# A recurrent graph network on one core: eight batches side by side in the state buffer, and a convolution result written in order of time

## The chip, the cores and the metric

The kernel runs on one core of a Trainium2 chip. Time is device time in microseconds (us) from one launch of the whole program to its end. Engines: PE (TensorE, matmuls; PEld its weight loads), ACT (ScalarE), DVE (VectorE), POOL (GpSimd), SP (issues the DMAs). Each works through its own instructions strictly in order; semaphores make one wait for another.

## What is computed

`x` is [128 batches, 128 time steps (or nodes), 128 features]. Two graph layers, each with a residual and a layer norm around it:

```python
x = layernorm(x + L0(x, adj))        # two linear maps with batch norms over all batches and nodes
x = layernorm(x + L1(x, adj))

def L1(x, adj):
    h = relu(einsum('ts,bsh->bth', adj, x @ Wg0 + bg0))
    h = relu(einsum('ts,bsh->bth', adj, h @ Wg1 + bg1))
    for p in range(1, 5):                       # windows of p time steps
        nw = 128 // p
        wins = h[:, :nw*p].reshape(B*nw, p, H)
        last = lstm_last(Wih[p-1], Whh[p-1], bih[p-1], bhh[p-1], wins)   # p steps from zero
        h = h.at[:, arange(nw)*p + p - 1].set(last)
    return h
```

An LSTM step is `g = x_t @ Wih.T + h @ Whh.T + bias`, `i, f, gg, o = split(g)`, `c = sig(f)*c + sig(i)*tanh(gg)`, `h = sig(o)*tanh(c)`.

## The kernel before

Features lie on the 128 partitions, batches and time steps along the free axis. Phases A and B (up to about 150 us) make L0; this change leaves them alone. Phase C is L1, done for 8 groups of 16 batches, a group being four chunks of four batches (512 columns). PE's matmuls of phase C are, for each group and chunk `j`: `norm1` (a transpose into L1's input), `agg1`, `lin1`, `lin2`, `agg2` (the two graph convolutions, in fp32), then the recurrences, then `norm2` (a matmul with a scaled identity that turns the state back to time on partitions).

A recurrence unit is named by three digits, `psc`: window length p, step s, part c. For p = 1 a unit is one chunk (`110` to `113`, 512 columns); for p = 2, 3 and 4 it is eight batches (512, 336 and 256 columns; c is 0 or 1). The units with p = 1 and 2 are thread `x` of a group, those with p = 3 and 4 are thread `y` of the group before it, so that two groups are under way at once. A `+` behind a name is a unit of the last group, which has both halves in thread x. Its steps are:

- `input` and `hidden`, PE: three fp16 matmuls for each gate (high weights with high data, low with high, high with low). `input` reads the state as its moving operand, from `h0` for p = 1 and from `H` for p = 2 to 4; `hidden` reads `hst`, which is contiguous.
- `gates`, ACT: sigmoid or tanh out of PSUM into `gbuf` (or a third slot of it inside `z`), one instruction a gate; `tanh`, ACT: tanh of the cell.
- `c1` (first step), `fc`, `ig`, `cell`, `h`: elementwise, DVE or POOL.
- `hi`: the new hidden state as fp16 (ACT or DVE), and `lo`: what fp16 left out (DVE or POOL). They go to `H` for p = 1 and for the last step of a window, else to `hst`.

`H` holds a group's state as fp16 high and low parts. `BI` says how many batches lie side by side: with 4, the layout is four regions, each of 128 time steps by four batches, so four fp16 values (8 bytes) are adjacent, and a unit of eight batches reads two regions. `agg2`'s result has its columns in order batch, time; it goes to `h0` as it is, so the p = 1 units compute in order batch, time, and their `hi` and `lo` write H transposed (`batches`, L430): neighbouring elements of the instruction land 8 bytes apart. `hi` and `lo` of p = 2 to 4 write runs of four (`windows`, L423).

`norm2` loads H as the stationary operand, one batch at a time: 128 columns, `BI` elements apart.

In the trace `z` is the name of everything that lies in one large tensor (`h0`, `H`, `x1`, `xin`, `opA`, `opB`, gate slots), so `z` as an operand has to be told by line and shape: L813 is `hi` on ACT, L1021 `hi` on DVE, L1025 `lo` on DVE, L1106 `lo` on POOL, L825 ACT's part and L1052 DVE's part of `agg2`, L816 ACT's copy of `agg1`, L773 the gates.

What runs when is written out by hand: the strings `PE_FIRST/LOOP/LAST`, and the same for ACT, DVE and POOL, give each engine's order. LOOP is run for groups 1 to 6 (about 80.6 us each), FIRST before it and LAST behind it. `AWAY` says which engine does a step that has a choice (`"a"` ACT, `"p"` POOL, else DVE).

PE's waits for the steps above are these: `input` of `21c` waits for `lo` of both chunks `11(2c)` and `11(2c+1)`; the first `input` of thread x in a group waits, gate by gate, for `agg2`'s DVE part; `hidden` waits for `hi` and then `lo` of the step before; `lin1.0` waits for ACT's copy of `agg1.0`.

Of the kernel before, what the change touches and what calls it, by code (L numbers as in the profile page):

```python
# [92 lines left out]
def gate_no(u, q):  # L93
# [21 lines left out]
    input.320 hidden.320 lin2.3 agg2.2 input.321 agg2.3 hidden.321 input.110 input.111 input.112 input.330
    input.113 hidden.330 input.210 input.331 hidden.331 input.211 input.220 hidden.220 input.410 input.221
    hidden.221 input.411 input.420 hidden.420 input.310+ input.421 input.311+ input.320+ hidden.421 hidden.320+
    input.430 hidden.430 input.321+ hidden.321+ input.431 input.330+ hidden.431 hidden.330+ input.331+ hidden.331+
    input.440 hidden.440 input.410+ input.441 input.411+ input.420+ hidden.420+ hidden.441 input.421+ hidden.421+
# [3 lines left out]
    yT.0- yT.1- yT.2- yT.3- yT.0 apply1.1- agg1.0 agg1.1 yT.1 lin1.0 lin1.1 apply1.2- apply1.3- agg1.2 lin2.0
    lin2.1 yT.2 agg1.3 agg2.0 lin1.2 yT.3 gates.110.igo tanh.110 agg2.1 lin2.2 hi.110 lin2.3 agg2.2 gates.111.igo
    tanh.111 agg2.3 gates.112.igo gates.113.i tanh.112 gates.113.go tanh.113 hi.112 hi.113 gates.210.igo
    gates.211.i tanh.210 gates.211.go apply1.1 tanh.211 gates.220.figo tanh.220 gates.221.fig apply1.2 gates.221.o
    apply1.3 tanh.221"""
ACT_LOOP = """
    agg1.0 gates.310.i agg1.1 agg1.2 agg1.3 gates.310.g lin1.0 yT.0 gates.310.o yT.1 lin1.1 gates.311.i tanh.310
    gates.311.g lin1.2 gates.311.o tanh.311 hi.310 yT.2 hi.311 gates.320.figo tanh.320 gates.321.figo gates.330.f  # L130
    tanh.321 gates.330.i lin2.0 gates.330.go tanh.330 gates.331.f lin2.1 gates.331.ig yT.3 gates.331.o tanh.331
    gates.410.ig agg2.0 lin2.2 gates.410.o tanh.410 agg2.1 lin2.3 gates.411.igo tanh.411 gates.420.f agg2.2
    gates.420.igo agg2.3 apply1.1 gates.421.f tanh.420 gates.421.ig gates.110.ig gates.421.o gates.110.o tanh.110
    tanh.421 gates.430.figo hi.110 gates.111.i hi.421 gates.111.go tanh.430 gates.431.fi tanh.111 gates.431.g
    gates.112.ig gates.431.o gates.112.o gates.113.ig tanh.112 gates.113.o tanh.431 tanh.113 gates.440.f hi.112
    gates.440.igo hi.431 hi.113 gates.210.igo gates.441.fi tanh.210 gates.211.i gates.441.g gates.211.g gates.441.o
    tanh.440 gates.211.o tanh.211 hi.440 tanh.441 gates.220.fig hi.441 gates.220.o apply1.2 tanh.220 apply1.3
    gates.221.figo apply2.0 apply2.1 tanh.221"""
ACT_LAST = """
# [1019 lines left out]
```

## Time and profile before

| what | value |
|---|---|
| median of 3 runs | 820.07 us (819.66 to 820.73) |
| the profiled execution, its own time | 819.79 us |
| its span, first to last instruction | 818.0 us |
| busy: PE, DVE, ACT, POOL | 95%, 80%, 81%, 17% |
| mean granted TensorE clock | 0.99 |

How to read it: busy time of PE is modelled and a busy PE is not a PE at its peak, so the prediction goes by the starts of matmuls: where PE's matmuls follow each other without a wait, the distance of two starts is what one of them costs. On the other engines one instruction begins shortly before the last one ends.

### The profile page before, as it was taken

The page shows a single profiled execution, that of the slowest core. Times are in us where ns is not written, and L with a number is a line of the kernel's source. Part 1 is how long each engine was busy: PE and PEld are TensorE (multiplying, and loading weights), DVE is VectorE, ACT ScalarE, POOL GpSimd, SP SyncE. Part 2 cuts the span into 40 slices and gives each one's busy share as a digit, 9 for nine tenths or more (in the row PEclk, how much of TensorE's full clock was granted, in tenths as well). Part 3 has the DMA queues.
Part 4 walks back from the last instruction along what each step waited for, and adds up shares of the span by engine and source line. Part 5 has one row for each costly group of instructions (what it writes and reads, how often), then busy time and mean ns, then how long its engine had stood idle before and what let it go on. Part 6 is the DMA issues. An engine that isn't in the chain of part 4 may idle for free.

```text
span 818.0 us, 14774 instructions
## 1 busy us (share of the span) xinstructions
PE 776.2 (95%) x4999; PEld 511.7 (63%) x4999; DVE 655.5 (80%) x1632; ACT 663.1 (81%) x1352; POOL 135.6 (17%) x126
## 2 busy tenths in 40 slices
PE   8999999898999999999999999999999999999992
PEld 7776444473686568656855685568556856746782
DVE  3999977668587978797879787978797888588788
ACT  3777796488879887988898789878987998797784
POOL 0000000101112221222122212221122212112213
PEclk9999999999999999999999999999999999999996
DMA  7442000200000020002000200020002000000002
GB/s 242 117 118 74 1 0 0 77 27 26 27 2 1 2 103 1 2 11 94 1 1 17 87 2 1 28 78 1 1 26 78 1 1 26 26 2 1 1 2 103
DMA packets 16047, 28.83 MB, mean 35 GB/s; under 512 B 2288, under 2 KB 3440, under 8 KB 15728
## 3 DMA queue, kind: packets, MB, share of 16 engines
q1 hardware_dynamic: 15984, 28.02, 10.7%
q8 instruction: 36, 0.59, 0.3%
q14 instruction: 27, 0.22, 0.1%
HBM read 19.62 MB, written 8.39 MB: 34 GB/s over the span
## 4 chain that ended last, share of the span: by engine, by line
PE 51%; DVE 24%; ACT 17%; issue 4%; POOL 2%; SPq 1%; DMA 1%; POOLq 0%; DVEq 0%; ACTq 0%
PE ps L514 50%; ACT gbuf_x L773 4%; ACT gbuf_y L773 3%; DVE z L1025 3%; ACT z L813 2%; DVE lst_y L955 2%; DVE cell_x L993 2%; DVE z L1057 2%; PE ps L666 2%; DVE gbuf_x L1016 2%; POOL lmv_y L1090 1%; ACT z L773 1%; DVE cell_x L1009 1%; ACT gbuf_x L786 1%; ACT z L799 1%
## 5 line engine op out<-in xcount | busy, mean ns | idle before, releaser
L514 PE MATMUL ps<-z,W 128*128 128x256 f16 (+2 forms) x1872 | 322.3, 323 | 12.7 <-DVE z L1025 11.0
L514 PEld LDWEIGHTS ps<-z,W 128*128 128x128 f16 x1872 | 174.7, 97 | 139.5 <-DVE z L1025 15.5
L773 ACT ACTIVATE gbuf_y<-ps,gbias 128x256 f32<-128x256 f32 (+1 forms) x252 | 117.7, 511 | 17.1 <-PE ps L514 16.9
L773 ACT ACTIVATE gbuf_x<-ps,gbias 128x512 f32<-128x512 f32 (+2 forms) x194 | 118.8, 665 | 8.3 <-PE ps L514 7.9
L514 PE MATMUL ps<-hst_y,W 128*128 128x256 f16 (+1 forms) x840 | 117.0, 286 | 0.5
L773 ACT ACTIVATE z<-ps,gbias 128x256 f32<-128x256 f32 (+2 forms) x178 | 91.3, 576 | 18.7 <-PE ps L514 18.5
L514 PEld LDWEIGHTS ps<-hst_y,W 128*128 128x128 f16 x840 | 80.1, 97 | 25.8 <-DVE hst_y L1025 3.7
L514 PE MATMUL ps<-adj_t,z 128*128 128x128 f32 x512 | 65.9, 276 | 1.4 <-DVE z L984 0.7
L514 PEld LDWEIGHTS ps<-adj_t,z 128*128 128x128 f32 x512 | 61.7, 191 | 5.4 <-ACT gbuf_x L773 1.6
L514 PE MATMUL ps<-hst_x,W 128*128 128x512 f16 (+2 forms) x312 | 60.4, 343 | 0.0
L514 PE MATMUL ps<-z,hst_x 128*128 (+1 forms) x128 | 55.2, 593 | 1.7 <-ACT z L758 1.7
L514 PE MATMUL ps<-gbuf_y,hst_x 128*128 128x512 f16 x219 | 52.5, 379 | 1.8 <-DVE gbuf_y L854 1.8
L1090 POOL TENSOR_TENSOR lmv_x<-lmv_x,minus_half 128x8 f32<-128x8 f32 x16 | 26.4, 1652 | 139.4 <-DVE lmv_x L975 139.4
L758 ACT ACTIVATE z<-z,bn x64 | 45.2, 805 | 4.9 <-DVE bn L907 4.9
L1016 DVE SCALAR_TENSOR_TENSOR gbuf_x<-gbuf_x 128x512 f32<-128x512 f32 (+2 forms) x57 | 37.4, 657 | 11.3 <-ACT gbuf_x L786 11.3
L786 ACT ACTIVATE gbuf_x<-cell_x 128x512 f32<-128x512 f32 (+2 forms) x57 | 35.2, 617 | 13.4 <-DVE cell_x L1009 10.7
L728 ACT ACTIVATE z<-ps 128x1024 f32 (+1 forms) x32 | 32.8, 1024 | 16.2 <-PE ps L514 16.2
L514 PEld LDWEIGHTS ps<-hst_x,W 128*128 128x128 f16 x312 | 30.0, 98 | 24.7 <-DVE hst_x L1025 0.6
L514 PEld LDWEIGHTS ps<-z,hst_x 128*128 128x128 f32 x128 | 24.2, 190 | 32.3 <-issue 30.9
L799 ACT ACTIVATE z<-z,lmv_x 128x128 f32<-128x128 f32 x96 | 39.4, 492 | 3.3 <-DVE lmv_x L977 3.3
L873 DVE BATCH_NORM_STATS2 hst_y<-z (+1 forms) x64 | 41.0, 681 | 0.0
L1016 DVE SCALAR_TENSOR_TENSOR gbuf_y<-gbuf_y 128x256 f32<-128x256 f32 (+1 forms) x70 | 32.6, 466 | 9.6 <-ACT gbuf_y L786 9.6
(148 smaller groups left out, 1336.2 us busy)
## 6 DMA issues: line engine op xcount, KB each, us to landing
gbuf_y<-in_xn_dram SPq DMA_DIRECT2D x32, 256.0 KB, 2.7
z<-in_xn_dram SPq DMA_DIRECT2D x32, 256.0 KB, 3.3
out_dram<-z SPq DMA_DIRECT2D x32, 256.0 KB, 2.0
gbuf_x<-in_WihT_dram SPq DMA_DIRECT2D x1, 1024.0 KB, 5.1
gbuf_x<-in_WhhT_dram SPq DMA_DIRECT2D x1, 1024.0 KB, 7.4
...
```

What stands on the lines that cost most here:

```text
L514: return pe.matmul(o, w, m, start=start, stop=stop, skip_group_check=True)
L666: last = pe.transpose(o[:, b * P:(b + 1) * P], yT[:, j % 2, b * P:(b + 1) * P], ident)
L728: a(z[:, :, bass.ds(k * CH, CH)], ps[:, 2 + 2 * (i % 2):4 + 2 * (i % 2), :], ACT.Copy, scale=1.0 / WS).then_inc(z_cp, 1)
L758: a(at, at, ACT.Relu, bias=bn1[:, 3, h:h + 1], scale=bn1[:, 2, h:h + 1]).then_inc(r_act, 1)
L773: a(gate_buf(u, q), gate_bank(g, u, q), ACT.Tanh if q == "g" else ACT.Sigmoid, bias=gbias[:, at:at + 1], scale=scale).then_inc(g_a[t], 1)
L786: a(gate_buf(j, "i"), cell[t][:, j.c % 2, 0:j.n], ACT.Tanh).then_inc(tc_a[t], 1)
L799: last = a(x1[:, g % 3, at], xin[:, j, b * P:(b + 1) * P], ACT.Identity, bias=lmv["x"][:, g % 2, 6, k:k + 1], scale=lmv["x"][:, g % 2, 5, ...
L813: a(h_out(g, u, 0), folded(gate_buf(u, "g"), u), ACT.Copy).then_inc(hi_s[t]["a"], 1)
L873: last = v.bn_stats(stats1[:, h, bass.ds(k, 1), :].rearrange("p a s -> p (a s)"), z[:, h, bass.ds(k * CH, CH)])
L1016: v.scalar_tensor_tensor(out=gate_buf(u, "g"), in0=gate_buf(u, "o"), scalar=HS, in1=gate_buf(u, "i"), op0=ALU.mult, op1=ALU.mult).then_inc ...
L1025: v.tensor_tensor(h_out(g, u, 1), folded(gate_buf(u, "g"), u), h_out(g, u, 0), ALU.subtract).then_inc(lo_s[t]["v"], 1)
L1090: gp.tensor_tensor(lmv[t][:, g % 2, 5, some], lmv[t][:, g % 2, 4, some], minus_half[:], ALU.pow).then_inc(rs_p[t], 1)
```

## The change

- `BI` goes from 4 to 8: H is now two regions, each of 128 time steps by eight batches. A unit of eight batches reads and writes one region, in runs of eight values (16 bytes). `norm2`'s stationary columns are 8 elements (16 bytes) apart in place of 4 (8 bytes).
- `agg2`'s result is written to `h0` in order time, batch: both instructions (ACT's high part, DVE's low part) now read PSUM with a step of 128 floats (512 bytes) from one element to the next, and write contiguously.
- So the p = 1 units compute in order time, batch, and their `hi` and `lo` write runs of four into a region of eight (`places` in place of `batches`).
- All four orders are new, and so is `AWAY`. In a loop group, ACT gives to DVE: `lin1.2`, `lin2.0`, `lin2.2`, `apply1.2`, and `hi` of 110, 421, 431 and 440, and takes `hi` of 330 and 411. POOL gives to DVE `c1.310`, `lo` of 320, 321, 421 and 441, and `fc.420`, and takes `c1.110` and `lo` of 311 and 330.

```diff
-BI = 4
+BI = 8
 ...
         def windows(hp, u, t):
-            r0, nr = u.b0 // BI, max(u.nb // BI, 1)
-            v = by_time(hp)[:, r0:r0 + nr, t:t + u.p * (u.nw - 1) + 1:u.p, :]
-            return v[:, 0, :, :] if nr == 1 else v
+            return by_time(hp)[:, u.c, t:t + u.p * (u.nw - 1) + 1:u.p, :]
-        def batches(hp, u):
+        def places(hp, u):
             b = u.b0 % BI
-            return by_time(hp)[:, u.b0 // BI, :, b:b + u.nb].rearrange("p t b -> p b t")
+            return by_time(hp)[:, u.b0 // BI, :, b:b + u.nb]
+        def timed(ap):
+            return ap.rearrange("p (b t) -> p t b", t=P)
+        def by_four(ap):
+            return ap.rearrange("p (t b) -> p t b", b=CB)
 ...
-                        a(h0[:, j, 0, :], ps[:, j, :], ACT.Relu).then_inc(h0h_a, 1)
+                        a(by_four(h0[:, j, 0, :]), timed(ps[:, j, :]), ACT.Relu).then_inc(h0h_a, 1)
 ...
-                        v.scalar_tensor_tensor(out=h0[:, j, 1, :], in0=ps[:, j, :], scalar=0.0, in1=h0[:, j, 0, :],
+                        v.scalar_tensor_tensor(out=by_four(h0[:, j, 1, :]), in0=timed(ps[:, j, :]), scalar=0.0,
+                                               in1=by_four(h0[:, j, 0, :]),
                                                op0=ALU.max, op1=ALU.subtract).then_inc(h0l_d, 1)
 ...
-    "lin1": {"a": {0, 1, 2}},
-    "lin2": {"a": {0, 1, 2, 3}},
-    "apply1": {"a": {1, 2, 3}},
+    "lin1": {"a": {0, 1}},
+    "lin2": {"a": {1, 3}},
+    "apply1": {"a": {1, 3}},
```

Two places show the new orders. The first is DVE in a loop group, from `h.112` on, before the change (rows: `h.112`, `h.113`, `lo.431`, `lo.112`, the last stage of `moments1.1`, `lo.113`, `c1.210`); `hi_a_x` is the semaphore of a `hi` made by ACT, and a line number is one below in the changed file:

```order
L1016 SCALAR_TENSOR_TENSOR z<-z 128x512 [waits tc_a_x,g_a_x]
L1016 SCALAR_TENSOR_TENSOR gbuf_x<-gbuf_x 128x512 [waits tc_a_x,g_a_x]
L1025 TENSOR_TENSOR hst_y<-z,hst_y 128x256 [waits hi_a_y]
L1025 TENSOR_TENSOR z<-z 128x4x128 [waits hi_a_x]
L977 TENSOR_TENSOR lmv_x<-lmv_x 128x8 [waits rs_p_x]
L1025 TENSOR_TENSOR z<-gbuf_x,z 128x4x128 [waits hi_a_x]
L993 TENSOR_TENSOR cell_x<-gbuf_x 128x512 [waits g_a_x]
```

And the same stretch in the changed kernel, from `h.112` to `c1.210`:

```order
L1015 SCALAR_TENSOR_TENSOR z<-z 128x512 [waits tc_a_x,g_a_x]
L1015 SCALAR_TENSOR_TENSOR z<-z 128x256 [waits tc_a_y,g_a_y]
L1020 CAST hst_y<-z 128x256 [waits h_d_y]
L997 TENSOR_TENSOR gbuf_y<-gbuf_y,cell_y 128x256 [waits g_a_y]
L1015 SCALAR_TENSOR_TENSOR gbuf_x<-gbuf_x 128x512 [waits tc_a_x,g_a_x]
L1024 TENSOR_TENSOR hst_y<-z,hst_y 128x256 [waits hi_v_y]
L976 TENSOR_TENSOR lmv_x<-lmv_x 128x8 [waits rs_p_x]
L1002 TENSOR_TENSOR gbuf_y<-gbuf_y 128x256 [waits g_a_y]
L1024 TENSOR_TENSOR z<-z 128x128x4 [waits hi_a_x]
L1024 TENSOR_TENSOR z<-gbuf_x,z 128x128x4 [waits hi_a_x]
L1008 TENSOR_TENSOR cell_y<-gbuf_y 128x256 [waits fc_v_y,ig_d_y]
L992 TENSOR_TENSOR cell_x<-gbuf_x 128x512 [waits g_a_x]
```

Work of thread y (`hi.431` on DVE itself, `fc.440`, `ig.440`) has moved between `h.112` and the two `lo`, `lo.431` no longer waits for ACT, and the two `lo` write runs of four.

The second place is DVE around `agg2` in a loop group, before (rows: `agg2.0` and `.1`, `moments1.0.e`, `ig.420`, `agg2.2`, `cell.420`, `agg2.3`, `fc.421`, `h.420`):

```order
L1052 SCALAR_TENSOR_TENSOR z<-ps,z 128x512 [waits h0h_a] x2
L977 TENSOR_TENSOR lmv_x<-lmv_x 128x8 [waits rs_p_x]
L1003 TENSOR_TENSOR z<-z 128x256 [waits g_a_y]
L1052 SCALAR_TENSOR_TENSOR z<-ps,z 128x512 [waits h0h_a]
L1009 TENSOR_TENSOR cell_y<-z 128x256 [waits fc_p_y,ig_d_y]
L1052 SCALAR_TENSOR_TENSOR z<-ps,z 128x512 [waits h0h_a]
L998 TENSOR_TENSOR gbuf_y<-gbuf_y,cell_y 128x256 [waits g_a_y]
L1016 SCALAR_TENSOR_TENSOR z<-z 128x256 [waits tc_a_y,g_a_y]
```

And after (`cell.420`, `stats1.3`, `agg2.1` to `.3`, `h.420`, `fc.421`, `hi.420`):

```order
L1008 TENSOR_TENSOR cell_y<-z 128x256 [waits fc_v_y,ig_d_y]
L954 BN_STATS lst_x<-z 128x6 [waits y_d]
L954 BN_STATS lst_x<-z 128x6 x3
L1051 SCALAR_TENSOR_TENSOR z<-ps,z 128x512 [waits h0h_a] x3
L1015 SCALAR_TENSOR_TENSOR z<-z 128x256 [waits tc_a_y,g_a_y]
L997 TENSOR_TENSOR gbuf_y<-gbuf_y,cell_y 128x256 [waits g_a_y]
L1020 CAST hst_y<-z 128x256 [waits h_d_y]
```

Three of the four now stand in one block, directly ahead of `h.420` and `hi.420`.

## Rows read from the trace of the kernel before

**Rows 1.** The page's head: span, then busy time of each engine.
```profile
span 818.0 us, 14774 instructions
...
PE 776.2 (95%) x4999; PEld 511.7 (63%) x4999; DVE 655.5 (80%) x1632; ACT 663.1 (81%) x1352; POOL 135.6 (17%) x126
```

**Rows 2.** Windows, one loop group: length, busy by engine (instructions), clock, DMA share, GB/s.
```profile
363.19:443.79 80.60, 78.09 (x538) 52.66 (x539) 66.88 (x174) 69.42 (x149) 16.67 (x15) 1.00 0.08 27
```

**Rows 3.** Waits, whole span: who waited for whom, us in total, times, longest.
```profile
PE ps L514 <- DVE z L1025: 11.0, 9, 2.7
...
PE ps L514 <- ACT z L816: 6.9, 6, 1.2
```

**Rows 4.** Timeline of PE (start, us, operation, count, idle before), p = 3, `input.330` and `hidden.330`.
```profile
383.13 1.93 PE L514 MATMUL ps<-z,W 128*128 128x336 f16 x12
384.90 1.87 PE L514 MATMUL ps<-hst_y,W 128*128 128x336 f16 x12
386.61 0.38 PE L514 MATMUL ps<-bias_x,bias_w 128*128 128x512 f16 x1
```

**Rows 5.** Timeline of PE: `input.221`, `norm2.2`, `hidden.221`, `norm2.3` (p = 2).
```profile
437.31 2.87 PE L514 MATMUL ps<-z,W 128*128 128x512 f16 x12
440.02 0.61 PE L514 MATMUL ps<-idh,z 128*128 128x128 f16 x8
440.47 2.75 PE L514 MATMUL ps<-hst_x,W 128*128 128x512 f16 x12
443.06 0.61 PE L514 MATMUL ps<-idh,z 128*128 128x128 f16 x8
```

**Rows 6.** Timeline of PE in the last part: `input.430`, `hidden.430`, then `input.321+`.
```profile
758.42 1.55 PE L514 MATMUL ps<-z,W 128*128 128x256 f16 x12
759.81 1.47 PE L514 MATMUL ps<-hst_y,W 128*128 128x256 f16 x12
761.12 2.04 PE L514 MATMUL ps<-z,W 128*128 128x336 f16 x12
```

**Rows 7.** Groups of instructions by shape: busy us, mean ns of one, idle before.
```profile
L813 ACT ACTIVATE z<-gbuf_x 128x512 f16<-128x512 f32 x16 | 21.8, 1363 | 0.0
L825 ACT ACTIVATE z<-ps 128x512 f16<-128x512 f32 x32 | 19.2, 606 | 0.0
L1025 DVE TENSOR_TENSOR z<-z 128x512 f16<-128x512 f32 x8 | 10.5, 1307 | 0.2 <-ACT z L813 0.2
L1025 DVE TENSOR_TENSOR hst_x<-gbuf_x,hst_x 128x512 f16<-128x512 f32 x8 | 5.5, 691 | 0.0
L1025 DVE TENSOR_TENSOR z<-gbuf_y,z 128x336 f16<-128x336 f32 x7 | 3.5, 498 | 0.0
L1025 DVE TENSOR_TENSOR hst_y<-gbuf_y,hst_y 128x336 f16<-128x336 f32 x14 | 7.0, 502 | 0.0
L1052 DVE SCALAR_TENSOR_TENSOR z<-ps,z 128x512 f16<-128x512 f32 x32 | 21.4, 684 | 8.6 <-ACT z L825 8.6
```

**Rows 8.** The same view, PE's weight loads of H (`norm2`).
```profile
L514 PEld LDWEIGHTS ps<-idh,z 128*128 128x128 f16 x256 | 17.4, 116 | 8.5 <-POOL z L1106 3.9 <-DVE z L1025 0.4
```

**Rows 9.** Timeline of DVE, the chain into `input.211`: `h.113`, `lo.431`, `lo.112`, `lo.113`.
```profile
423.44 0.68 DVE L1016 SCALAR_TENSOR_TENSOR gbuf_x<-gbuf_x 128x512 f32<-128x512 f32 x1
426.19 0.42 DVE L1025 TENSOR_TENSOR hst_y<-z,hst_y 128x256 f16<-128x256 f32 x1 [2.06 <-ACT hst_y L813]
426.53 1.31 DVE L1025 TENSOR_TENSOR z<-z 128x512 f16<-128x512 f32 x1
...
427.69 1.30 DVE L1025 TENSOR_TENSOR z<-gbuf_x,z 128x512 f16<-128x512 f32 x1
```

**Rows 10.** Timeline of PE, `input.211` in a loop group.
```profile
429.09 4.91 PE L514 MATMUL ps<-z,W 128*128 128x512 f16 x21 [1.16 <-DVE z L1025]
```

**Rows 11.** Timeline of PE, `input.210` and on, in the first part.
```profile
186.89 8.59 PE L514 MATMUL ps<-z,W 128*128 128x512 f16 x30 [2.72 <-DVE z L1025]
```

**Rows 12.** Windows, what follows that wait; columns as in rows 2.
```profile
186.90:190.30 3.40, 3.40 (x10) 1.09 (x11) 3.19 (x6) 2.86 (x5) 0.00 (x0) 0.62 0.00 0
```

More of the change, by code:

```diff
@@ L107 @@
 PE_LOOP = """
-    agg1.0 agg1.1 agg1.2 input.310 agg1.3 lin1.0 lin1.1 lin1.2 lin1.3 input.311 norm1.0 input.320 norm1.1
-    hidden.320 input.321 hidden.321 input.330 hidden.330 lin2.0 norm1.2 input.331 lin2.1 hidden.331 agg2.0 lin2.2
-    norm1.3 input.410 agg2.1 lin2.3 input.411 input.420 agg2.2 hidden.420 agg2.3 input.421 hidden.421 input.110
+    agg1.0 agg1.1 agg1.2 agg1.3 input.310 lin1.0 lin1.1 input.311 input.320 lin1.2 norm1.0 hidden.320 lin2.0
+    input.321 hidden.321 norm1.1 input.330 norm1.2 hidden.330 input.331 hidden.331 lin2.1 lin2.2 input.410 lin1.3
@@ L111 @@
+    agg2.0 agg2.1 norm1.3 input.411 agg2.2 lin2.3 input.420 hidden.420 input.421 agg2.3 hidden.421 input.110
     input.430 hidden.430 input.111 input.431 hidden.431 input.112 input.113 input.440 hidden.440 input.210
-    input.441 hidden.441 input.211 input.220 hidden.220 norm2.0 norm2.1 input.221 norm2.2 hidden.221 norm2.3"""
+    input.441 hidden.441 input.211 input.220 norm2.0 norm2.1 hidden.220 input.221 hidden.221 norm2.2 norm2.3"""
 PE_LAST = """
-    agg1.0 agg1.1 agg1.2 input.310 agg1.3 lin1.0 lin1.1 lin2.0 lin1.2 agg2.0 input.311 lin2.1 lin1.3 agg2.1 lin2.2
@@ L115 @@
[L115 to L119, printed above, removed]
@@ L120 @@
-    norm2.0 input.430+ hidden.430+ norm2.1 input.431+ hidden.431+ norm2.2 norm2.3 input.440+ hidden.440+ input.441+
-    hidden.441+ norm2.0+ norm2.1+ norm2.2+ norm2.3+"""
-ACT_FIRST = """
[L123 to L127, printed above, removed]
@@ L128 @@
-ACT_LOOP = """
[L129 to L138, printed above, removed]
@@ new lines @@
+    agg1.0 agg1.1 agg1.2 agg1.3 input.310 lin1.0 lin1.1 lin2.0 input.311 lin1.2 agg2.0 lin2.1 lin2.2 lin1.3 agg2.1
+    input.320 lin2.3 hidden.320 agg2.2 input.321 agg2.3 hidden.321 input.110 input.111 input.112 input.330
+    hidden.330 input.113 input.331 input.210 hidden.331 input.211 input.220 hidden.220 input.410 input.221
+    input.411 hidden.221 input.420 hidden.420 input.310+ input.421 hidden.421 input.311+ input.320+ input.430
+    hidden.320+ hidden.430 input.321+ hidden.321+ input.431 hidden.431 input.330+ hidden.330+ input.331+
@@ new lines @@
+    hidden.331+ input.440 hidden.440 input.410+ input.441 input.411+ hidden.441 input.420+ hidden.420+ input.421+
+    norm2.0 hidden.421+ norm2.1 input.430+ hidden.430+ norm2.2 input.431+ hidden.431+ norm2.3 input.440+
+    hidden.440+ input.441+ hidden.441+ norm2.0+ norm2.1+ norm2.2+ norm2.3+"""
+ACT_FIRST = """
+    yT.0- yT.1- yT.2- yT.3- yT.0 apply1.1- agg1.0 agg1.1 lin1.0 apply1.3- yT.1 yT.2 lin1.1 agg1.2 yT.3 agg1.3
+    lin2.1 agg2.0 gates.110.i agg2.1 gates.110.g agg2.2 gates.110.o tanh.110 lin2.3 gates.111.igo agg2.3 tanh.111
+    gates.112.igo gates.113.ig tanh.112 gates.113.o tanh.113 hi.112 hi.113 gates.210.igo tanh.210 gates.211.igo
+    tanh.211 gates.220.figo apply1.1 tanh.220 gates.221.fig apply1.3 gates.221.o tanh.221"""
@@ L449, in h_out @@
             if u.p == 1:
-                return batches(H[:, g % 2, part, :], u)
+                return places(H[:, g % 2, part, :], u)
             if u.s == u.p:
```

127 lines of the change are left out of this document (68 added, 59 removed), and 4 rows, old and new, of the table AWAY.

## The prediction

> **What bounds the kernel now.** I read the page's head first: PE is busy 95% of an 818.0 us span, DVE and ACT about 80% [rows 1]. The window of one loop group says the same: of 80.60 us PE is busy 78.09, DVE 66.88, ACT 69.42 [rows 2], so in a group DVE has 13.7 us to spare and ACT 11.2. PE's own order is therefore the path almost everywhere, and two things can shorten it: matmuls that take less, and PE's waits. The list of waits names the two that repeat: PE on a `lo` of DVE written to `z`, 11.0 us in 9 times, and PE on ACT's copy of `agg1`, 6.9 us in 6 times [rows 3]. Then I read PE's timeline for the distance of starts, and DVE's for the chain behind the first wait.
>
> The profiled execution took 819.79 us, 1.8 more than its span; the median of the three runs is 820.07. I make the sum on the span and add 1.8.
>
> **A. The moving reads of H.** A matmul of `input` reads runs of four fp16 values, one of `hidden` reads the same number contiguously. From distances of starts: p = 2, (440.02 - 437.31)/12 = 0.226 us against (443.06 - 440.47)/12 = 0.216 [rows 5]; p = 3, (384.90 - 383.13)/12 = 0.1475 against (386.61 - 384.90)/12 = 0.1425 [rows 4]; p = 4, (759.81 - 758.42)/12 = 0.116 against (761.12 - 759.81)/12 = 0.109 [rows 6]. The surplus is 10, 5 and 7 ns for 128, 84 and 64 runs. By the code a group has 42, 66 and 90 such matmuls, so all surplus together is 8 x (42 x 10 + 66 x 5 + 90 x 7) ns = 11.0 us. The change halves the number of runs. No row shows runs of eight; the bounds are nothing (the surplus belongs to any pattern that is not one line) and all 11.0 (eight values read as a contiguous row does). If each run costs its share, half of it goes, 5.5. I take three quarters, 8.1, between the half and the whole.
>
> **B. `hi` and `lo` of p = 1.** They now write elements 8 bytes apart: ACT's `hi` takes 1363 ns, DVE's `lo` 1307, where a contiguous 512-element `lo` takes 691 [rows 7]. After the change they write runs of four. For that there are rows: at 336 elements `lo` takes 498 ns into H in runs of four and 502 into `hst` [rows 7]. So each `lo` falls by about 0.6 us, 32 of them, and each `hi` on ACT by some 0.7 (its nearest contiguous row is the 606 ns of L825 [rows 7]).
>
> Where this lies on the path: in a loop group `h.113` starts at 423.44, DVE then stands for 2.06 us behind `lo.431`, which waits for an ACT that is busy with slow `hi`, and `lo.112` and `lo.113` follow, ending at 427.69 + 1.30 = 428.99 [rows 9]. PE starts `input.211` at 429.09 after 1.16 us idle [rows 10]. After the change, behind `h.113` (0.68) come `lo.431` (0.42), a short moment, `ig.440` (0.42) and two `lo` of 0.69: at most 3.1 us from 423.44, which is 426.5. PE could use it at 427.9. The wait goes, with 1.4 us to spare, in all six loop groups: 6 x 1.16 = 7.0 us. The last part has two waits of this kind, 11.0 - 7.0 - 2.7 = 1.3 us together; I count 0.9. In the first part PE waits 2.72 us before `input.210` [rows 11], and then works 3.40 us at a granted clock of 0.62, part of it at 1.2 GHz in place of 2.4 [rows 12]: 0.38 x 3.4 = 1.3 us more. That wait should go, but the next one behind it is `lo.113` before `input.211`, whose tanh depends on PE's last p = 1 matmuls and moves much less; I count 2.1 of these 4.0. B is -10.0, between -6 (the first part gives nothing, and half of the loop waits return elsewhere) and -12.3 (all of it).
>
> **C. `agg2` out of PSUM with a step of 512 bytes.** 32 instructions on ACT of 606 ns and 32 on DVE of 684 [rows 7]. No row shows such a read. From below I see no reason for a gain; from above the nearest rows are the writes with a small step, 0.76 us more than 606 on ACT and 0.62 more than 691 on DVE [rows 7]. ACT and DVE can carry 4 x 0.76 and 4 x 0.62 us a group [rows 2]. What is queued behind: on DVE `h.420` and `hi.420`, for which `hidden.430` waits. From the end of `agg2.3` on PE to `hidden.430` there are now `hidden.421`, `input.110` and `input.430`: 12 x 0.109 + 9 x 0.216 + 12 x 0.116 = 4.6 us. The chain is ACT 0.61, DVE 0.68, then `h.420`, `fc.421`, `hi.420`, `ig.421`, `cell.421`, `lo.420`, six steps of a 256-column unit at the 0.42 of `lo.431` at most [rows 9], 2.5: 3.8, and 5.2 at the upper price. So at worst 0.6 us a group there; if the block of three `agg2` waits one for another, 1.4 a group, 11 in all. I take +1.0, most of it in the first part, where `agg2` stands between the p = 1 units.
>
> The Trainium skill (Vector Engine (DVE) Microarchitecture Reference, 5.2 Measured stream behaviour on trn2) gives 1.73 ns for a column where one source hops at every element, and 1.054 where all is contiguous, in the state buffer; as an estimate from that page the DVE half would cost 512 x 0.68 = 0.35 us more. By that C would still be hidden and the sum the same; no run here shows such a source in PSUM.
>
> **D. `norm2`'s weight loads.** 256 loads of 128 columns, now 16 bytes apart instead of 8. Eight matmuls follow each other in 440.47 - 440.02 = 0.45 us, 56 ns each, with a load before each [rows 5], and a load's record is 116 ns [rows 8]. A load with the doubled step may hide as before (0), or take twice as long and push the matmuls to 112 ns: 256 x 56 ns = 14.3 us. I take 10 ns each, 2.6 us, near the lower end, since the present step costs nothing in the distances.
>
> **E. New orders and a fuller DVE.** Per loop group DVE saves 4 x 0.6 for `lo` and takes three `lin` copies of 512 out of PSUM (at the 0.68 of L1052 [rows 7]), an `apply1` (as large, counted twice) and, net of what it gives away, five steps of 256 or 336 columns (0.50 at most [rows 7]): at most 2.0 + 1.4 + 2.5 - 2.4 = +3.5 us, of 13.7 to spare [rows 2]. ACT loses three copies of 0.6, one slow `hi`, 0.7 on two others and an `apply1`, over 5 us. That is covered while PE has matmuls to do. Not covered is the end of a group: ACT's copy of `agg1.0` stands behind `tanh.221`, which stands behind DVE's backlog of `norm2` work, and costs PE 6.9 us in 6 times [rows 3]. The new order puts no less before `cell.221`. Bounds: all 6.9 gone, or doubled. I take +1.0.
>
> **The sum.** 818.0 - 8.1 - 10.0 + 1.0 + 2.6 + 1.0 = 804.5; with 1.8 around it **806.3 us**. With A between -5.5 and -11.0, D between 0 and 5, and a little for E, it lies between 799 and 812.
>
> **Rivals.**
> 1. *Full promise.* Runs of eight read like a contiguous row (A = -11.0), loads still hide (D = 0), E = 0: 818.0 - 11.0 - 10.6 + 1.0 + 1.8 = 799.2, and with the waits on `agg1` shortened by half 795.8. For it: DVE writes runs of four at full speed [rows 7]. Against: PE's reads of runs of four don't go at full speed [rows 4 to 6].
> 2. *Only the waits.* The surplus stays (A = 0) and new waits on the fuller DVE take a third of B: 818.0 - 6.7 + 1.0 + 2.6 + 1.0 + 1.8 = 817.7. For it: the surplus is not proportional to the runs (84 runs cost less than 64).
> 3. *Slower: the stationary read decides.* H's columns each come from 16 bytes of their own, and the loads double: D = +14.3. With A = 0 and new waits as in 2: 818.0 - 6.7 + 1.0 + 14.3 + 1.0 + 1.8 = 829.4; it ends slower than before from (6.7 - 2.0)/256 = 18 ns a load on if A is nothing, and from 50 ns on if A is 8.1. For it: a load of H already has 116 ns on record [rows 8]. Against: at 8 bytes the distance is 56 ns, no more than 128 columns take elsewhere (a quarter of the 0.216 for 512) [rows 5]. The Trainium skill (Advanced Engine Details and Errata, SBUF Cachelines) speaks for this rival: a line is 16 bytes, and at least two accesses must hit a line to hide its latency. By that rule runs of four are already free, so A would be 0, and a column in each line is not. The trace disagrees with the first half, by the 10 ns for p = 2, and no row shows the second.
> 4. *The writes don't speed up*, since a run of four now has a gap behind it. The rows of `lo` for p = 3, with gaps as well, speak against it at 498 to 502 ns [rows 7]; B would be 0 and the time 818.0 - 8.1 + 1.0 + 2.6 + 1.0 + 1.8 = 816.3.
>
> **Chances.** Forecast (799 to 812) 0.50, rival 1 0.20, rivals 2 and 4 together 0.17, of which 0.05 within 0.2% of before; rival 3 0.10, and 0.03 for other ways to be slower. About 0.2%, 1.6 us, is what a measurement of this kernel can tell from no change. Faster: 0.50 + 0.20 + 0.12 = 0.82; same 0.05; slower 0.13. The range reaches from the lower end of rival 1, 795, to 818, which holds the forecast and rivals 1, 2 and 4 nearly whole.
>
> **What the changed profile would show.** A: `input` of p = 2, 3, 4 at distances near 0.218, 0.144 and 0.111 us. B: `hi` and `lo` of 11c near 650 and 690 ns, no idle of PE before `input.211` in the loops, under 1 us before `input.210` in the first part, and a list of waits where PE on DVE's `lo` sums to under 4 us. C: L824 above 606 and L1051 above 684 ns, with no wait of PE for them. D: eight matmuls of `norm2` in 0.45 to 0.55 us. E: PE's wait for the copy of `agg1` still near 7 us, a loop group of about 78.8 us. The forecast is wrong if `norm2` takes 0.9 us for eight matmuls, if the distances in A stay, or if PE shows a new wait of over 0.5 us that comes back in each group.

## The result and the profile after

| kernel | median, us | against before |
|---|---|---|
| before (4 runs beside it) | 820.32 | |
| changed (4 runs) | 788.25 (787.59 to 789.7) | 0.9612 [0.9596, 0.9629] |
| forecast | 806.3, range 795 to 818 | |

The change is faster by 32 us, more than twice the 13.5 us that the sum gave, and the time lies below the range. The page's head of the changed kernel, for [rows 1]:

```profile
span 785.8 us, 14774 instructions
...
PE 760.0 (97%) x4999; PEld 518.6 (66%) x4999; DVE 657.5 (84%) x1723; ACT 618.9 (79%) x1281; POOL 122.4 (16%) x106
```

PE's busy time fell by 16 us, and its idle time by as much (818.0 - 776.2 = 41.8 before, 25.8 now). One loop group in the view by windows, for [rows 2], shows the same halves:

```profile
352.65:429.36 76.71, 76.38 (x542) 53.60 (x540) 66.88 (x187) 63.98 (x140) 14.99 (x12) 1.00 0.09 29
```

80.60 became 76.71 us. DVE is busy exactly as long as before (66.88), since what it saves on `lo` it spends on ACT's former work; ACT has 5.4 us less. The waits of PE, for [rows 3]:

```profile
PE ps L513 <- DVE z L1024: 2.9, 3, 1.5
```

The 11.0 us for DVE's `lo` are down to 2.9, and the line for ACT's copy of `agg1` (6.9 us) has gone. I had assumed that this second wait would stay.

**Reads of H.** PE's timeline (start, us), for [rows 5], [rows 4] and, for p = 4, [rows 6]: `input.221`, `hidden.221`, `norm2.2` with `norm2.3`; then `input` and `hidden` of p = 3; then of p = 4.

```profile
500.35 2.75 PE L513 MATMUL ps<-z,W 128*128 128x512 f16 x12
502.94 2.75 PE L513 MATMUL ps<-hst_x,W 128*128 128x512 f16 x12
505.53 1.15 PE L513 MATMUL ps<-idh,z 128*128 128x128 f16 x16
506.51 3.79 PE L513 MATMUL ps<-adj_t,z 128*128 128x128 f32 x32
...
452.94 1.87 PE L513 MATMUL ps<-z,W 128*128 128x336 f16 x12
454.65 1.91 PE L513 MATMUL ps<-hst_y,W 128*128 128x336 f16 x12
...
465.87 1.47 PE L513 MATMUL ps<-z,W 128*128 128x256 f16 x12
467.18 1.47 PE L513 MATMUL ps<-hst_y,W 128*128 128x256 f16 x12
468.49 1.47 PE L513 MATMUL ps<-z,W 128*128 128x256 f16 x12
```

(502.94 - 500.35)/12 = 0.216, (454.65 - 452.94)/12 = 0.1425, (467.18 - 465.87)/12 = 0.109: the whole surplus has gone. `norm2` takes (506.51 - 505.53)/16 = 0.061 us a matmul, 0.056 before.

**Writes and `agg2`.** Groups by shape (busy, mean ns), for [rows 7] and [rows 8]:

```profile
L812 ACT ACTIVATE z<-gbuf_x 128x512 f16<-128x512 f32 x8 | 5.2, 645 | 0.3 <-DVE gbuf_x L1015 0.3
L1024 DVE TENSOR_TENSOR z<-gbuf_x,z 128x512 f16<-128x512 f32 x32 | 22.0, 688 | 0.9
L824 ACT ACTIVATE z<-ps 128x512 f16<-128x512 f32 x32 | 19.0, 593 | 3.5 <-PE ps L513 3.5
L1051 DVE SCALAR_TENSOR_TENSOR z<-ps,z 128x512 f16<-128x512 f32 x32 | 20.8, 682 | 3.7 <-ACT z L824 3.7
L513 PEld LDWEIGHTS ps<-idh,z 128*128 128x128 f16 x256 | 18.3, 148 | 6.2 <-DVE z L1024 3.1 <-POOL z L1106 1.9
```

`hi` and `lo` are at 645 and 688 ns as priced, and the reads of PSUM with a step of 512 bytes cost nothing (593 for 606, 682 for 684). Distances and row times leave the question of the orders open; the runs take the change apart for that.

In what follows "idle" of a stretch is what the starts of PE's matmuls are apart beyond the usual distance of their kind, worked out over all matmuls of the stretch. Matmuls that are longer because the granted clock is low count there too.

### The profile page after: what moved, and what is told of

It reads as the page before. It is cut to its first block, busy times and chain, and to the rows that moved or that the text cites. A ratio compares the mean times of both kernels' runs of the same rounds, so it can differ in the third digit from the quotient of the medians.

```text
span 785.8 us, 14774 instructions
## 1 busy us (share of the span) xinstructions
PE 760.0 (97%) x4999; PEld 518.6 (66%) x4999; DVE 657.5 (84%) x1723; ACT 618.9 (79%) x1281; POOL 122.4 (16%) x106
## 4 chain that ended last, share of the span: by engine, by line
PE 61%; DVE 21%; ACT 8%; issue 3%; POOL 3%; DMA 2%; SPq 1%; DVEq 0%; ACTq 0%
PE ps L513 60%; DVE z L983 3%; DVE lst_y L954 3%; POOL lmv_y L1090 3%; ACT gbuf_x L772 3%; PE ps L665 1%; DVE z L1057 1%; DVE cell_x L1008 1%; ACT gbuf_y L772 1%; DVE cell_x L992 1%; DVE gbuf_x L1015 1%; ACT gbuf_x L785 1%; DMA gbuf_x<-in_WhhT_dram 1%; DVE hst_x L1024 1%; DMA z<-in_xn_dram 1%
## 5 line engine op out<-in xcount | busy, mean ns | idle before, releaser
L513 PE MATMUL ps<-z,W 128*128 128x256 f16 (+2 forms) x1872 | 308.7, 318 | 1.9 <-DVE z L1024 1.9
L513 PEld LDWEIGHTS ps<-z,W 128*128 128x128 f16 x1872 | 180.8, 98 | 109.7 <-DVE z L1024 5.8
L772 ACT ACTIVATE gbuf_y<-ps,gbias 128x256 f32<-128x256 f32 (+1 forms) x252 | 115.9, 504 | 22.9 <-PE ps L513 22.4
L772 ACT ACTIVATE z<-ps,gbias 128x256 f32<-128x256 f32 (+2 forms) x178 | 87.7, 565 | 17.0 <-PE ps L513 16.5
L513 PE MATMUL ps<-adj_t,z 128*128 128x128 f32 x512 | 63.7, 276 | 1.1 <-DVE z L983 1.1
L1090 POOL TENSOR_TENSOR lmv_y<-lmv_y,minus_half 128x8 f32<-128x8 f32 x16 | 31.0, 1936 | 126.0 <-DVE lmv_y L974 126.0
L1090 POOL TENSOR_TENSOR lmv_x<-lmv_x,minus_half 128x8 f32<-128x8 f32 x16 | 29.8, 1865 | 87.4 <-DVE lmv_x L974 87.4
```

What stands on the lines that cost most here:

```text
L513: return pe.matmul(o, w, m, start=start, stop=stop, skip_group_check=True)
L772: a(gate_buf(u, q), gate_bank(g, u, q), ACT.Tanh if q == "g" else ACT.Sigmoid, bias=gbias[:, at:at + 1], scale=scale).then_inc(g_a[t], 1)
L1090: gp.tensor_tensor(lmv[t][:, g % 2, 5, some], lmv[t][:, g % 2, 4, some], minus_half[:], ALU.pow).then_inc(rs_p[t], 1)
```

## Experiments

### One: the parts of the change, one at a time

`layout_old_orders` is the changed file with these strings and this table of the kernel before; `orders_old_layout` the reverse:

```diff
-PE_FIRST, PE_LOOP, ... POOL_LAST, AWAY   (changed)
+PE_FIRST, PE_LOOP, ... POOL_LAST, AWAY   (before)
```

> The changed kernel's layout and code (eight batches side by side, agg2 written by time, p = 1 in order of time) with the four orders and AWAY of the kernel before. Theory (layout and orders share the gain): the matmul distances fall to 0.216, 0.1425, 0.109 us (-11.0 + 1.6 for norm2's loads) and the waits for DVE's lo fall as I priced them (-10.0), so 820.3 - 19.4 = 801; PE's wait before lin1.0 for ACT's copy of agg1.0 stays at 1.1 to 1.3 us in each loop group, and the 12 to 13 us down to 788.3 are the orders' work. Rival (the layout did it all, the orders only fit it): 788 to 792, and the wait before lin1.0 is short here too.

> The kernel before with only the changed kernel's four orders and AWAY; the layout is the old one (BI = 4, agg2 in order batch, time; p = 1 writes 8 bytes apart). Theory (the orders need the faster hi and lo): hi and lo of p = 1 still take about 1.3 us, four of each a group, so ACT and DVE are later than the orders assume by some 2 us at the 11c block; the wait before lin1.0 shrinks by 1 us a group, others grow: 812 to 824, near the kernel before. Rival (the orders are a gain of their own, independent of the layout): 820.3 - 12.5 = 808 or less.

The next two split the layout. `side8_old_orders` is the kernel before with `BI = 8` and nothing else. `time4_old_orders` has `agg2` by time and `BI = 4`; this is its difference to `layout_old_orders`, the old `windows` left out:

```diff
-BI = 8
+BI = 4
 ...
+            if u.p == 1:
+                return ap.rearrange("p (w b) -> p w b", b=CB)
+            return ap.rearrange("p (r w b) -> p r w b", w=u.nw, b=BI)
```

> The kernel before with BI = 8 alone: reads of H in runs of eight, norm2's columns 16 bytes apart, agg2 still in order batch, time, and hi and lo of p = 1 now written 16 bytes apart instead of 8; orders of before. Theory: matmul distances fall to those of contiguous rows (-11.0), norm2 +1.6, hi and lo of p = 1 stay at about 1.3 us since neither 8 nor 16 bytes are a run: 820.3 - 9.4 = 811. Rival (a write 16 bytes apart costs more than one 8 bytes apart): the wait before input.211 grows by two times what a lo grows, so each 0.1 us on a lo is 1.4 us in all, 813 at 1.45 us and above 820 at 2 us.

> The kernel before with agg2's result written by time and p = 1 computed by time, but BI = 4, so its hi and lo write one contiguous row, and the reads of H stay runs of four; orders of before. Theory: hi 620, lo 690 ns, the waits for lo fall as priced, distances of matmuls stay at 0.226, 0.1475, 0.116: 820.3 - 10.0 = 810. Rival (faster DVE and ACT also shorten the chain to the copy of agg1 and the small waits for hi and lo, which I had left at nothing): 820.3 - 10 - 6 = 804 or less, with the wait before lin1.0 below 0.6 us.

| kernel | median, us | ratio to before | span | a loop group (2 to 6): matmuls + idle |
|---|---|---|---|---|
| before | 819.53 | | 818.0 | 76.75 + 3.85 |
| time4_old_orders | 803.75 | 0.9799 [0.9776, 0.9821] | 802.5 | 76.75 + 1.85 |
| layout_old_orders | 797.37 | 0.973 [0.9707, 0.9753] | 795.4 | 75.63 + 2.29 |
| orders_old_layout | 816.01 | 0.9951 [0.9936, 0.9965] | 813.7 | 76.74 + 3.1 to 3.9 |
| side8_old_orders | 885.4 | 1.0795 [1.077, 1.082] | 883.4 | 75.63 + 13.2 to 14.9 |
| changed | 788.25 | 0.9612 [0.9596, 0.9629] | 785.8 | 75.63 + 0.7 to 1.5 |

Rows 1, 2, 3 and the last are a ledger: writing by time -15.8, eight side by side -6.4, orders -9.1 us. The last row is from another sitting, in which the kernel before took 820.32, so the orders' share is good to about 1 us (the spans give 9.6). The layout with old orders was 797.4, 3.6 below my 801 and 5.4 above the upper end of the rival's 788 to 792; its wait before `lin1.0` was 1.25 us, as the theory said. The orders alone gave 3.5 us (ratio clear of 1), 9.1 on the new layout: most of their gain needs it, as the theory said, and the wait before `input.211` was there again (1.53 us). The wait before `lin1.0` was down to 0.2 us with the new orders on the old layout too, so it is the orders that remove it. `time4_old_orders` came to the rival's number, 803.75, but not by its reason, since the wait for `agg1` stayed (first line; the second is the same wait in `layout_old_orders`):

```profile
PE ps L519 <- ACT z L821: 6.9, 6, 1.1
...
PE ps L515 <- ACT z L817: 6.5, 6, 1.1
```

What went besides the named 1.32 us of a group was a handful of small ones: 0.22 before the `lo` part of `hidden.431`, 0.19 before that of `hidden.441`, 0.08 and 0.09 near `input.113` and `input.210`. All are gone where `hi` and `lo` are fast.

`side8_old_orders` was far outside both: the theory had 811, and the rival's slope gives some 828 for the `lo` of 2.5 us that came. Its writes, 16 bytes apart, and PE's wait for them:

```profile
L813 ACT ACTIVATE z<-gbuf_x 128x512 f16<-128x512 f32 x16 | 40.1, 2505 | 0.0
L1025 DVE TENSOR_TENSOR z<-z 128x512 f16<-128x512 f32 x8 | 19.9, 2484 | 0.2 <-ACT z L813 0.2
...
PE ps L514 <- DVE z L1025: 47.7, 16, 3.9
...
549.10:554.90 5.80, 5.80 (x14) 1.98 (x15) 5.37 (x13) 4.54 (x10) 0.00 (x0) 0.50 0.01 3
```

1.3 us became 2.5, the wait before `input.211` became 3.7 us, and behind it PE ran 5.8 us at a granted clock of 0.50, the lower of its two levels (1.2 in place of 2.4 GHz). So eight side by side with the old `agg2` is a loss of 66 us: the two parts are not independent, and eight side by side pays only once `agg2` writes by time.

### Two: what the orders removed

> The changed kernel with one step of ACT's loop order put back near where the kernel before has it: apply1.3 (four instructions, 1.5 us) stands between tanh.220 and the last two gates of 221, directly ahead of apply2.0, apply2.1, tanh.221 and the copy of agg1.0, instead of 8 us earlier. Theory (the wait before lin1.0 is ACT's own queue at the group's end, and the orders removed it by moving apply1 away): the copy of agg1.0 comes 1.0 us later (1.5 less the 0.5 that ACT stands before apply2.0), PE's wait before lin1.0 goes from 0.2 to 1.1 or 1.2 us in each of six groups: 788.3 + 6 = 794. Rival (the wait depends on DVE's cell.221, which stands behind norm2's sums): no more than 0.2 us a group, 788 to 789.5.

```diff
-    ... gates.441.g apply1.3 gates.441.o ... tanh.220 gates.221.go apply2.0 apply2.1 tanh.221
+    ... gates.441.g gates.441.o ... tanh.220 apply1.3 gates.221.go apply2.0 apply2.1 tanh.221
```

> The changed kernel with PE's loop order alone changed: norm2.0 and norm2.1 stand behind hidden.220 again, as in the kernel before, 2.6 us later; DVE's and ACT's orders are the new ones, in which sum2.0 stands ahead of h.441 and h.211. Theory (DVE is what the group's end hangs on, and the new DVE order needs norm2 early): DVE stands 2 to 2.6 us at sum2.0, hidden.221 and the copy of agg1.0 come late, 2 to 3 us a group: 800 to 806. Rival (DVE and ACT have room for 2.6 us there): within 1 us a group, 788 to 794.

```diff
-    input.220 norm2.0 norm2.1 hidden.220 input.221 hidden.221 norm2.2 norm2.3
+    input.220 hidden.220 norm2.0 norm2.1 input.221 hidden.221 norm2.2 norm2.3
```

First the group's end on ACT in `layout_old_orders` (gates of 221, `apply2.0` and `.1`, `tanh.221`, copy of `agg1.0`; the first row is `apply1.3`), where PE starts `agg1.0` at 511.29 and waits for that copy from 516.2 to 517.5:

```profile
508.45 1.63 ACT L800 ACTIVATE z<-z,lmv_x 128x128 f32<-128x128 f32 x4
509.99 2.39 ACT L774 ACTIVATE gbuf_x<-ps,gbias 128x512 f32<-128x512 f32 x4
513.03 3.19 ACT L808 ACTIVATE z<-z,lmv_y 128x128 f32<-128x128 f32 x8 [0.65 <-DVE lmv_y L978]
516.32 0.63 ACT L787 ACTIVATE gbuf_x<-cell_x 128x512 f32<-128x512 f32 x1
516.86 0.58 ACT L817 ACTIVATE z<-ps 128x512 f32<-128x512 f32 x1
```

And in the changed kernel, where `agg1.0` starts at 506.51:

```profile
503.85 1.27 ACT L772 ACTIVATE gbuf_x<-ps,gbias 128x512 f32<-128x512 f32 x2 [2.45 <-PE ps L513]
505.02 0.62 ACT L785 ACTIVATE gbuf_x<-cell_x 128x512 f32<-128x512 f32 x1
505.54 1.26 ACT L772 ACTIVATE gbuf_x<-ps,gbias 128x512 f32<-128x512 f32 x2
507.33 3.19 ACT L806 ACTIVATE z<-z,lmv_y 128x128 f32<-128x128 f32 x8 [0.53 <-DVE lmv_y L976]
510.42 0.62 ACT L785 ACTIVATE gbuf_x<-cell_x 128x512 f32<-128x512 f32 x1
510.94 1.06 ACT L815 ACTIVATE z<-ps 128x512 f32<-128x512 f32 x2
```

The copy starts 5.57 us after PE's `agg1.0` in the one and 4.43 in the other. Before, both of ACT's `apply1` (3.1 us) stood in the last 12 us of the group; now ACT is so early that it waits 2.45 us for PE ahead of `gates.221`. `late_apply1` put one of them back: 794.39 us (0.9699 [0.9682, 0.9715]), 6.1 over the changed kernel, as the theory had it (794), and the copy is late again:

```profile
437.43 0.39 PE L513 MATMUL ps<-bias_x,bias_w 128*128 128x512 f16 x1 [0.58 <-ACT z L815]
```

By starts, 0.75 us stand before `lin1.0` and 0.44 around `agg1.1`, which waits for a bank that the late gate holds: together the 1.2 us that I had expected before `lin1.0` alone.

`norm2_behind_hidden` took 803.05 us (0.9799 [0.9783, 0.9816]), 14.8 over the changed kernel, as the theory had it (800 to 806). DVE stands at `sum2.0`:

```profile
DVE z L1057 <- PE ps L513: 14.6, 6, 2.4
```

and about 2.7 us a group reach PE, most of it as 1.16 within `input.221`, 0.56 in `hidden.221` and 0.96, in place of 0.17, before `lin1.0`. So in the changed kernel DVE's chain reaches the group's end as well. This run does not price what the earlier `norm2` brought: it puts PE's order back and leaves DVE's, and costs more than all new orders together gave (9.1). In `layout_old_orders` it is DVE that makes `apply2.0` late (1.74 us behind the start of `agg1.0`, 0.82 in the changed kernel). These rows are DVE's stage `e` of `moments2.0`, then POOL's stage `d`, for which it waits, and POOL's `lo.220`:

```profile
511.88 1.11 DVE L978 TENSOR_TENSOR lmv_y<-lmv_y 128x8 f32<-128x8 f32 x1 [1.15 <-POOL lmv_y L1092]
...
510.21 1.64 POOL L1092 TENSOR_TENSOR lmv_y<-lmv_y,minus_half 128x8 f32<-128x8 f32 x1 [4.49 <-DVE lmv_y L976]
511.81 1.16 POOL L1108 TENSOR_TENSOR z<-gbuf_x,z 128x512 f16<-128x512 f32 x1
```

In the changed kernel `fc.221` and `h.220` stand ahead of `sum2.2` and stage `e`, DVE has no wait there, and stage `e` is short:

```profile
504.92 0.68 DVE L997 TENSOR_TENSOR gbuf_x<-gbuf_x,cell_x 128x512 f32<-128x512 f32 x1
505.74 0.69 DVE L1015 SCALAR_TENSOR_TENSOR gbuf_x<-gbuf_x 128x512 f32<-128x512 f32 x1
506.35 0.68 DVE L1057 TENSOR_TENSOR z<-ps,z 128x512 f32<-128x512 f32 x1
507.13 0.17 DVE L976 TENSOR_TENSOR lmv_y<-lmv_y 128x8 f32<-128x8 f32 x1
```

### Three: do the savings add up?

> The changed kernel with BI = 4 again (agg2 by time and p = 1 in order of time stay, all orders and AWAY are the new ones). It takes A and D away under the new orders. Matmul bases go back to 0.226, 0.1475, 0.116 and 0.056 us. Theory (PE's time adds in full where PE waits little): 788.3 + 9.4 - 0.1 to 0.5 of idle a group = 795 to 797. Rival (the slower matmuls only fill waits): under the old orders the step from four to eight batches brought 6.4 us of the 9.4, the rest came back as idle of PE; if this holds here too, 794 to 795.

It took 794.71 us (0.9699 [0.9683, 0.9715]): by the medians the step from four to eight is 6.5 us under the new orders, nearly the 6.4 of the old ones. That is the rival's number, but the two kernels were timed in two sittings; by their ratios to the kernel before (0.9612 and 0.9699) and by their spans (785.8 and 792.9) the step is 7.1, and theory and rival lie too near to be told apart. The matmuls alone are 8.9 us shorter (1.12 in each loop group, 1.8 in the last part, 0.4 in the first); part of that came back as idle, 0.44 us a group under the old orders. Under the new ones the loops' idle was 4.0 us with four and 5.3 with eight. The next run says where part of that is from.

### Four: the wait that the new orders made

DVE's waits in the changed kernel have a line that is new:

```profile
DVE z L1030 <- DMA z<-in_xn_dram: 4.8, 5, 1.5
```

```diff
             load(1)
+            load(2)
             for g in range(1, GROUPS - 1):
-                load(g + 1)
+                if g + 2 < GROUPS:
+                    load(g + 2)
                 store(g - 1)
```

> The changed kernel with one edit in SP's queue: the load of the next group's input (xin) is issued one group earlier, ahead of the store of the group before, not behind it. In the changed kernel the store waits for apply2.3 at the end of a loop group, the load stands behind it, and the new DVE order has sum1.0 6 places earlier than before, so DVE waits for the DMA 4.8 us in 5 times, the longest 1.5 us, and PE 0.08 to 0.86 us before lin2.0 in the same groups. Theory (that DMA wait reaches PE): the wait for the DMA goes, PE's waits before lin2.0 (1.5 us in all) and part of those before hidden.320 go, 788.3 - 1.5 to 2.5 = 786 to 787. Rival (the next wait, for PE's norm1.0 or ACT, is as late): no change, 788.0 to 788.6.

785.96 us (0.9596 [0.9582, 0.9609]). The line is gone, every loop group takes 76.1 to 76.2 us with 0.4 to 0.6 idle, where the changed kernel's went up to 77.2 with 1.5. To compare in one sitting:

> The changed kernel itself, beside the one with the early load on the same chip, since their difference of 2.3 us came from two sittings. Theory (the early load is a gain of its own): 787.5 to 788.5, above the other by 1.5 to 2.5 us. Rival (the 2.3 us are the difference of two sittings; the kernel before too measured 820.3 in one and 819.1 in the other): 786.5 to 787, within 1 us of the other.

> The changed kernel with the input's load one group earlier in SP's queue, beside the changed kernel itself. Theory: 785.5 to 786.3. Rival: within 1 us of the changed kernel.

787.76 us (0.9623 [0.9609, 0.9636]) and 785.50 (0.9592 [0.9578, 0.9605]), before 818.92: 2.3 us, as the theory had it. This is the fastest kernel of the study.

### Five: the price of an access pattern

> The changed kernel with other access patterns, to price them; what it computes in the recurrences is not the reference's. input of p = 2 to 4 reads the high part of H in single values (2 bytes, period p values) and the low part in runs of two; norm2's weight loads read columns 1, 2, 4 and 16 values apart for chunks 0, 1, 2, 3; hi and lo of 110 and 112 write runs of two, 16 bytes apart, of 111 single values 16 bytes apart, of 113 runs of four as before. Theory (a moving read costs by the piece, about 0.08 ns for each run, once it is below 16 bytes): single values 0.216 + 512 x 0.08 = 0.257 us for p = 2, runs of two 0.237. Rival (it costs by the ratio of run to period, or is one fixed surplus for any run below 16 bytes): 0.226 for both. Loads: 62 ns a matmul at 16 bytes, 56 at 8 and less; at 32 bytes, if it goes on by 6 ns for each doubling 68, if it grows with the distance 74 or more. Writes: if the price is by the piece, runs of two take 0.69 + 0.75 x (1307 - 691) / 1000 = 1.15 us or so on DVE and single values 2.0 to 2.5 us as in the kernel with eight side by side and the old agg2.

> The changed kernel with other reads of H, to price them; its recurrences don't compute the reference's. High part: runs of eight values, as in the changed kernel, but shifted by four values, so that each run lies across two aligned pieces of 16 bytes. Low part: p = 2 runs of four in every eight, shifted by two values (inside one piece); p = 3 and 4 as in the changed kernel, but input.411 and 421 read single values 16 bytes apart. Theory (a moving read costs 1.77 ns for each aligned 16-byte piece that it touches, or 0.42 ns for each column, whichever is more; it fits the nine distances so far): p = 2 high 128 pieces, 0.226 us, low 128 pieces, 0.226; p = 3 high 84 pieces, 0.149, low 0.143; p = 4 high 64 pieces, 0.113 to 0.116, low 0.109, and for input.411 and 421 256 pieces, 0.453. Rival (it is the length of a run that counts, 16 bytes reading as a contiguous row wherever it starts): high 0.216, 0.143, 0.109; and single values no dearer than the 0.227 they took 8 bytes apart.

The two took 916.09 and 810.45 us, one execution each; only rows of their traces are used.

Usual distance of starts, us, by what a matmul's moving operand reads. A piece is an aligned 16 bytes of H in which at least one value is read.

| columns | values read | pieces | distance | 1.77 ns a piece |
|---|---|---|---|---|
| 512 | contiguous or runs of 8 | 64 | 0.216 | 0.113 |
| 336; 256 | contiguous or runs of 8 | 42; 32 | 0.1425; 0.109 | 0.074; 0.057 |
| 512 | runs of 4, of 2, of 1 (every second) | 128 | 0.226 | 0.227 |
| 512 | runs of 8, shifted by 4 | 128 | 0.226 | 0.227 |
| 336 | runs of 4 | 84 | 0.1475 to 0.149 | 0.149 |
| 336 | runs of 8, shifted by 4 | 84 | 0.147 to 0.149 | 0.149 |
| 336 | runs of 2; of 1 (every third) | 126 | 0.217; 0.225 | 0.223 |
| 256 | runs of 4 | 64 | 0.116 | 0.113 |
| 256 | runs of 8, shifted by 4 | 64 | 0.110; step 2: 0.115 | 0.113 |
| 256 | runs of 2; of 1 (every fourth) | 128 | 0.227 | 0.227 |

The last case is in two rows of PE's timeline in `rates_shifted`, `input.421` and its follower: eight matmuls of 64 pieces and four that read single values 16 bytes apart, 256 pieces each.

```profile
399.05 2.90 PE L524 MATMUL ps<-z,W 128*128 128x256 f16 x12
401.77 1.07 PE L524 MATMUL ps<-adj_t,z 128*128 128x128 f32 x8
```

8 x 0.113 + 4 x 0.453 = 2.72, and 401.77 - 399.05 = 2.72. (One start behind a wide read comes 0.431 to 0.435 us after it, and the next one 0.02 later than usual, so the price is read from the sum.)

`rates` put its own theory out, a price by the run: p = 2 took 0.226 us in pairs and in single values. It also put out both forms of the rival: with the ratio of run to period as it was, p = 3 rose from 0.1475 to 0.22 and p = 4 from 0.116 to 0.227. `rates_shifted` then tried the price by the piece. It held for p = 2 and 3, where the rival (the length of a run) had 0.216 and 0.143, and for 256 pieces, which the rival had at no more than 0.227. For p = 4 it didn't decide: of the shifted runs only step 2 took 0.115, the others 0.110, nearer the rival's 0.109. So the price is by the piece, hidden as long as a column's 0.42 ns is more, and good to 6 ns.

`norm2`'s loads took 0.056 us a matmul at steps of 1, 2 and 4 values, 0.061 to 0.062 at 8 and 0.063 at 16 (I had expected 0.068 or more there): 64 pieces are free, 128 cost 6 ns, a wider step hardly more.

Writes, in `rates`: DVE's `hi` and `lo` of 110 (runs of two, 16 bytes apart), then of 111 (single values, 16 bytes apart):

```profile
453.03 0.42 DVE L1032 CAST z<-gbuf_x 128x512 f16<-128x512 f32 x1
454.43 0.69 DVE L1036 TENSOR_TENSOR z<-gbuf_x,z 128x512 f16<-128x512 f32 x1
456.06 1.32 DVE L1032 CAST z<-gbuf_x 128x512 f16<-128x512 f32 x1
457.89 2.50 DVE L1036 TENSOR_TENSOR z<-gbuf_x,z 128x512 f16<-128x512 f32 x1
```

Runs of two go at full speed (my 1.15 us was wrong), single values at 1.3 us when 8 bytes apart [rows 7] and 2.5 when 16. ACT's `hi` of 112, in runs of two, took 0.67 us.

## Why the prediction was wrong

The five terms against the runs, in us. E and B are the steps that failed: the wait for the copy of `agg1`, which I held to be fixed, and the small waits behind slow writes, which were in no term.

| term | predicted | measured | by |
|---|---|---|---|
| A and D, moving reads and loads | -8.1 + 2.6 = -5.5 | matmuls -8.9, time -6.4 | time4 to layout, old orders |
| B and C, writes, PSUM reads | -10.0 + 1.0 = -9.0 | -15.8 | before to time4 |
| E, orders | +1.0 | -9.1 | layout to changed (two sittings) |

- **E was wrong in kind.** I wrote that the copy of `agg1.0` stands behind `tanh.221`, that this stands behind DVE's backlog, and that "The new order puts no less before `cell.221`". That counted the steps on DVE and not their places: `norm2.0` and `.1` come 2.6 us earlier on PE, DVE no longer stands behind POOL in the middle of the chain, and ACT's `apply1` has left the group's end. All three stand in the order strings that I had. By starts, the wait before `lin1.0` fell from 1.26 to 0.17 us in five loop groups and from 1.26 to 0.32 in the last part: 6.4 us, nearly the bound of 6.9 that I had named and not taken. The spans of the two kernels lie 9.6 us apart; the other waits of the loop groups gave 1.9 more, those of the last part 1.9 (above all PE's wait ahead of `norm2.2` of the last group but one, 4.1 to 2.0 us), the first part 0.8, and 1.1 came back behind the last matmul. So I had also bounded the term by the one wait that has a line in the list, though the orders touch every wait. Of the three causes only ACT's is shown by itself (`late_apply1`, 6.1 us); how the rest of the 6.4 divides between the earlier `norm2` and DVE's freedom from POOL stays open.
- **B was mis-sized**, 10 against 15.8. The named wait went in all six groups, as worked out, and was 1.32 us by starts, not the 1.16 of the row. But a slow `hi` and `lo` also made waits of under 0.25 us each, 0.7 us a group, 4 us in all, in no term of the sum; the last part gave 2.9 instead of 0.9. In the first part I was too generous: 2.1 expected, 0.7 came, the wait before `input.210` falling only from 2.88 to 2.27 us by starts; the new orders then made 0.55 of it and 1.65 before `input.211`. The slow clock behind that wait was not a price that could be booked: in `time4_old_orders` a stretch of 3.4 us at a granted clock of 0.50 stayed, behind 2.3 us of idle by starts, and in `layout_old_orders` there was none behind the same idle. Between these two profiled executions that is 1.1 us which neither A nor D brought. Two figures of B don't follow from its text: with nothing from the first part and half of the loop waits back it is -4.4 and not -6, and the 10.6 in rival 1 is derived nowhere.
- **A was half right.** The mechanism (reads of H), the size (10, 5 and 7 ns) and the count were; "three quarters" (8.3 of 11.0, not the 8.1 that I wrote) stood between two readings of what the surplus is, and the experiments give a third: a price by the 16-byte piece, which eight values fill. Rival 1 had A right, as far as the matmuls go, and D nearly (0 against 1.5), and with E at half of the `agg1` wait (795.8) was still 7.5 us too slow.
- **D** was 6 ns a load, not 10. Rival 3 didn't happen. The Trainium skill (Advanced Engine Details and Errata, SBUF Cachelines) names the line of 16 bytes, which these runs bear out as the unit; that two accesses to a line hide its latency they don't: four fp16 values of a line still cost 10 ns in 226, and two double the time (0.227 for 256 columns).
- **C** cost nothing: 682 ns with the step and 684 without on DVE, 593 and 606 on ACT. The page of the Trainium skill from which I had estimated 0.35 us more for DVE (Vector Engine (DVE) Microarchitecture Reference, 5.2 Measured stream behaviour on trn2) speaks of the state buffer, and these rows read PSUM.
- **The sum as a form.** Part of A came back as idle (0.44 us a group), so here the savings on PE didn't add in full; and the new orders made a wait for a DMA that no term had, 2.3 us. Both are errors in the other direction, hidden by the larger one.
- **The range** reached no lower than rival 1, and none of my cases gave E more than 3.4 us (the second figure of rival 1), so all of them shared its error. A lower end with E at its own bound of -6.9 and A whole would have been 818.0 - 11.0 - 12.3 - 6.9 + 1.8 = 789.6, still above.
